# Experts of a two-layer decoder: the gate's products wait for the up weights' low parts by halves

## The chip, the cores and the metric

The program runs on one core of one Trainium2 chip. The metric is the device time of one execution in microseconds; the time of a kernel is the median of its runs.

## The reference

The reference is a decoder of two layers over 4 sequences of 512 tokens with 512 features in float32: self-attention, cross-attention and a mixture of experts, each behind a layer norm and added to its input. Only the routed experts matter here. For each token two experts are chosen, and for each chosen expert e

    h = silu(x @ Wgate[e]) * (x @ Wup[e])
    out += weight[e] * (h @ Wdown[e])

with 8 experts of 352 units in the first layer and 16 experts of 256 units in the second. A shared expert is added in both.

## The kernel before

Each mixture has three phases: a routing phase, `expert_phase`, and a shared phase. Every phase ends with a barrier of all engines, so that a phase that ends earlier lets the next one begin earlier.

The routing phase sorts the 4096 (token, expert) pairs into tiles of 128 slots that belong to one expert each, 39 tiles in the first layer and 47 in the second. `expert_phase` goes over these tiles in a software pipeline of depth 6, written out by hand for each engine as a function `step(st)`; `st.live(k)` says that the tile k steps back is worked on. One step works on several tiles at once, each at another stage.

All products are made of two-part float32 numbers: a matrix is split into a high part (a copy that is rounded to float32r) and a low part (the matrix less its high part), and one 128-deep product is three passes, high by high, high by low, low by high. A tile needs the gate's 12 products (4 chunks of the 512 features by three passes), 12 for up, and 9 (first layer) or 6 (second) for down.

What the engines do in one step, in their own order:

- **TensorE**: transposes h of the tile before (L3063) once h is there; the gate's 12 products of tile t (`products(st, 0, ...)`, the matmul at L3053); four transposes of x for tile t+1 (L3079); the 12 up products of tile t (L3053); the down products of tile t-1 (L3092).
- **ScalarE**: high part of hT for tile t-1 (L3010); high part of the first two chunks of the up weights of tile t+1 (L3002, through `split_half(0, ...)`); silu of tile t (L3022); high part of xT of tile t+1 (L3028); high part of the last two chunks of the up weights of t+1 (L3002); high part of the down weights of tile t (L3035); the copy of y of tile t-1 out of PSUM (L3041).
- **VectorE**: low part of hT of t-1 (L3114); low part of the first half of the up weights of t+1 (L3106); low part of xT of t+1 (L3125); h of tile t, the product of up and silu (L3132); low part of the second half of the up weights of t+1 (L3106). Gate and up weights of one expert lie side by side in the tile that is called up, so one half of it is two of the four chunks for both.
- **GpSimd**: the indirect DMA that gathers the x rows of a coming tile (L2989) and the low part of the down weights of tile t (L2995).
- **SyncE** issues the loads of indices (L2958), up weights (L2965) and down weights (L2972) and the store of y (L2976), each behind a wait for its buffer. The weight loads are conditional: they move bytes only for a tile whose expert is a new one.

The semaphore `up_lo_ready` is raised by one at each of VectorE's two low parts of the up weights, so it stands at 2t+1 after the first half of tile t and at 2t+2 after the second. SyncE waits for it too, before it loads the up weights of tile t+2 into the same buffer. In the kernel before, TensorE waits for

    pe.wait_ge(xT_lo_ready, t + 1)
    pe.wait_ge(up_lo_ready, 2 * t + 2)
    if not st.first(4):
        pe.wait_ge(h_ready, t)

ahead of the gate's first product. PSUM tiles of gate, up, h and x are single; weights, xT, h and hT have two buffers each.

Of the kernel before, what the change touches and what calls it, by code (L numbers as in the profile page):

```python
# [29 lines left out]
KD = D // P  # L30
# [36 lines left out]
def pipeline(e, n, depth, step, period=2):  # L67

    head = depth + period  # L70
    head += (n - head) % period
    assert n > head
    for s in range(head):
        step(Step(s, n, period))
    with e.Fori(0, (n - head) // period) as turn:
        for k in range(period):
            step(Step(head + k, n, period, turn))
    for s in range(n, n + depth):
        step(Step(s, n, period))
# [8 lines left out]
def three_passes(hi_a, lo_a, hi_b, lo_b):  # L88

    pairs = [(hi_a, hi_b)]  # L90
    if lo_b is not None:
        pairs.append((hi_a, lo_b))
    if lo_a is not None:
        pairs.append((lo_a, hi_b))
    return pairs

class Phase:
# [12 lines left out]
    def sem(self, name):  # L111
        self.sems.append(self.nc.alloc_semaphore(name=f"{self.name}_{name}"))
        return self.sems[-1]
# [2761 lines left out]
def expert_phase(nc, name, m, xn_dram, token_of_slot, plan_dram, w_up_dram, w_down_dram, y_out, ident_dram):  # L2875
# [13 lines left out]
    with ph.ctx:  # L2889
# [32 lines left out]
        up_lo_ready = sem("up_lo_ready")  # L2922
# [121 lines left out]
        @block.tensor  # L3044
        def _(pe):
            pe.wait_ge(consts_in, 32)

            def products(st, k, out, done):
                p = st.slot(4, 2)
                todo = [(u[:, c, :], w[:, c, k * U:(k + 1) * U]) for c in range(KD)  # L3050
                        for u, w in three_passes(xT_hi[p], xT_lo[p], up_hi[p], up_lo[p])]
                for n, (u, w) in enumerate(todo):
                    mm = pe.matmul(out[:, 0:U], u, w, start=n == 0, stop=n == len(todo) - 1)  # L3053
                mm.then_inc(done, 1)

            def step(st):
                if st.live(5):
                    t, p = st.item(5), st.slot(5, 2)
                    pe.wait_ge(h_ready, t + 1)
                    if not st.first(5):  # L3060
                        pe.wait_ge(hT_lo_ready, t)
                    for c in range(UC):
                        mm = pe.transpose(h_ps[:, c, :], h[p][:, c * P:(c + 1) * P], ident[:, :])  # L3063
                    mm.then_inc(h_ps_ready, 1)
                if st.live(4):
                    t, p = st.item(4), st.slot(4, 2)
                    pe.wait_ge(xT_lo_ready, t + 1)
                    pe.wait_ge(up_lo_ready, 2 * t + 2)
                    if not st.first(4):
                        pe.wait_ge(h_ready, t)  # L3070
                    products(st, 0, gate_ps, gate_ready)
                if st.live(3):
                    t, p = st.item(3), st.slot(3, 2)
                    q = st.slot(3, 4)
                    pe.wait_ge(gathered[q], 16 * st.uses(3, 4))
                    if not st.first(3):
                        pe.wait_ge(xT_lo_ready, t)
                    for c in range(KD):
                        mm = pe.transpose(x_ps[:, c, :], x[q][:, c * P:(c + 1) * P], ident[:, :])  # L3079
                    mm.then_inc(x_ps_ready, 1)  # L3080
                if st.live(4):
                    products(st, 1, up_ps, up_ready)
                if st.live(5):
                    t, p = st.item(5), st.slot(5, 2)
                    pe.wait_ge(hT_lo_ready, t + 1)
                    pe.wait_ge(dn_lo_ready, t + 1)
                    if st.reused(5, 2):
                        pe.wait_ge(y_ready, t - 1)
                    todo = [(u[:, c, :], w[:, c, :]) for c in range(UC)
                            for u, w in three_passes(hT_hi[p], hT_lo[p], dn_hi[p], dn_lo[p])]  # L3090
                    for n, (u, w) in enumerate(todo):
                        mm = pe.matmul(y_ps[p][:, :], u, w, start=n == 0, stop=n == len(todo) - 1)  # L3092
                    mm.then_inc(down_ready, 1)
            pipeline(pe, NTL, DEPTH, step, 4)

        @block.vector
# [516 lines left out]
```

## Time and profile before

| | |
|---|---|
| median of 3 runs | 2692.44 us (2690.57 to 2697.55) |
| the profiled execution's own time | 2683.98 us |
| its span, first to last instruction | 2682.5 us |
| mean granted TensorE clock | 0.906 |
| TensorE matmul busy | 2209.2 us, 82% |
| VectorE busy | 1752.1 us, 65% |
| ScalarE busy | 1219.9 us, 45% |
| GpSimd busy | 1138.3 us, 42% |

The busy shares are of the whole program. `expert_phase` runs from about 1120 to 1432 us (first layer) and from about 2315 to 2590 us (second layer). Times are from the span's start. In a row of the trace a number in square brackets is the time that the engine sat idle before the instruction, and behind the arrow stands what ended it.

### The profile page before, as it was taken

The numbers are of one execution on the slowest core, as the hardware profiler recorded it, in microseconds if no ns is written. First come the engines' busy times: TensorE is split into PE (matmuls) and PEld (weight loads), VectorE is DVE, ScalarE is ACT, GpSimd is POOL, SyncE is SP. The second block draws the span as 40 slices with busy tenths as digits, with TensorE's granted clock in tenths as the row PEclk, the third lists the DMA queues.
The fourth block names the chain that finished last, engine by engine and source line by source line (L and its number), as shares of the span: only waits on it lengthen the run. The fifth ranks groups of instructions, "written<-read, shape, count | busy, mean of one in ns | idle before, by whom it ended". The sixth has DMA issues, their size and how long they took to land. (4 is left out here: it accounts for less than half of the span.)

```text
span 2682.5 us, 40421 instructions
## 1 busy us (share of the span) xinstructions
PE 2209.2 (82%) x12020; PEld 1562.5 (58%) x12020; DVE 1752.1 (65%) x3139; ACT 1219.9 (45%) x1712; POOL 1138.3 (42%) x1010
## 2 busy tenths in 40 slices
PE   6769999958699939699997956599977969599989
PEld 5623333326466527588886845355456746488878
DVE  6558888827366774288885858666435865377755
ACT  2326777742333312178883224245522222388851
POOL 1235343332122245189994202122233433488862
PEclk9859999979899969899998978699968979899989
DMA  5552222227675441344434523434252231366555
GB/s 171 173 197 98 64 65 66 62 73 251 177 187 164 118 148 18 112 136 137 137 104 165 183 68 108 117 97 112 59 174 67 87 115 36 120 196 206 185 184 183
DMA packets 248378, 343.52 MB, mean 128 GB/s; under 512 B 59432, under 2 KB 140616, under 8 KB 244408
## 3 DMA queue, kind: packets, MB, share of 16 engines
q1 hardware_dynamic: 170472, 235.76, 28.4%
q0 software_dynamic: 35536, 85.20, 10.3%
q10 hardware_dynamic: 42240, 20.98, 2.6%
q8 instruction: 63, 1.03, 0.2%
q14 instruction: 67, 0.55, 0.1%
HBM read 341.43 MB, written 113.45 MB: 170 GB/s over the span
## 5 line engine op out<-in xcount | busy, mean ns | idle before, releaser
L1123 DVE TENSOR_REDUCE attn_neg_max<-attn_s_ps 128x1 f32<-128x512 f32 x512 | 322.7, 683 | 85.6 <-PE attn_s_ps L1067 85.1
L1030 ACT ACTIVATE attn_probs<-attn_st_ps 128x1024 f32<-128x1024 f32 x256 | 254.5, 1024 | 146.1 <-PE attn_st_ps L1048 145.2
L1067 PE MATMUL attn_s_ps<-attn_k_st,attn_q_st 48*128 48x512 f32 x512 | 207.6, 486 | 54.0 <-DMA attn_k_st<-kT_parts 32.8
L1067 PEld LDWEIGHTS attn_s_ps<-attn_k_st,attn_q_st 48*128 48x128 f32 x512 | 92.1, 199 | 222.3 <-DVE attn_neg_max L1123 173.1
L3106 DVE TENSOR_TENSOR ffn0experts_up_lo<-ffn0experts_up_raw,ffn0experts_up_hi 128x1408 fp32r<-128x1408 f32 x78 | 185.4, 2377 | 41.5 <-ACT ffn0experts_up_hi L3002 41.5
L2995 POOL TENSOR_TENSOR ffn0experts_dn_lo<-ffn0experts_dn_raw,ffn0experts_dn_hi 128x1536 fp32r<-128x1536 f32 x39 | 182.5, 4680 | 27.9 <-ACT ffn0experts_dn_hi L3035 27.9
L1643 DVE CUSTOM_DVE_ANT_0 attn_masked<-attn_s_ps,attn_mask 128x512 f32<-128x512 f32 (+3 forms) x256 | 120.8, 490 | 81.1 <-PE attn_s_ps L1581 78.9
L3106 DVE TENSOR_TENSOR ffn1experts_up_lo<-ffn1experts_up_raw,ffn1experts_up_hi 128x1024 fp32r<-128x1024 f32 x94 | 140.1, 1491 | 47.6 <-ACT ffn1experts_up_hi L3002 47.6
L1048 PE MATMUL attn_st_ps<-attn_q_st,attn_k_st 50*128 50x512 f32 x512 | 161.3, 461 | 1.3 <-ACT attn_probs L1030 0.7
L497 POOL TENSOR_TENSOR qkv_q_cos<-qkv_qkv,qkv_cos 128x640 f32<-128x640 f32 x32 | 52.0, 1627 | 249.5 <-ACT qkv_qkv L443 232.7
L2995 POOL TENSOR_TENSOR ffn1experts_dn_lo<-ffn1experts_dn_raw,ffn1experts_dn_hi 128x1024 fp32r<-128x1024 f32 x47 | 133.8, 2847 | 45.9 <-ACT ffn1experts_dn_hi L3035 45.9
L1551 ACT ACTIVATE attn_probs<-attn_st_ps 128x1024 f32<-128x1024 f32 (+3 forms) x128 | 89.8, 708 | 119.3 <-PE attn_st_ps L1568 118.4
L1086 PE MATMUL attn_o_ps<-attn_probs,attn_v 128*32 128x512 f32 x1024 | 141.6, 626 | 0.3
L1523 POOL TENSOR_SCALAR_AFFINE_SELECT attn_probs<-attn_probs 128x256 f32<-128x256 f32 x128 | 52.3, 408 | 173.5 <-ACT attn_probs L1551 173.4
L3002 ACT ACTIVATE ffn0experts_up_hi<-ffn0experts_up_raw 128x1408 fp32r<-128x1408 f32 x78 | 107.5, 1378 | 37.5 <-DMA ffn0experts_up_raw<-in_w_up 37.5
L1340 PE MATMUL cross_o_ps<-cross_probs,cross_v 128*128 128x512 f32 x256 | 121.1, 595 | 0.0
L1581 PE MATMUL attn_s_ps<-attn_k_st,attn_q_st 96*128 96x512 f32 (+3 forms) x256 | 102.2, 409 | 20.1 <-DMA attn_v<-v 15.0
L3002 ACT ACTIVATE ffn1experts_up_hi<-ffn1experts_up_raw 128x1024 fp32r<-128x1024 f32 x94 | 99.4, 1057 | 37.7 <-DMA ffn1experts_up_raw<-in_w_up 37.7
L1292 ACT ACTIVATE cross_probs<-cross_st_ps 128x1024 f32<-128x1024 f32 x64 | 65.7, 1026 | 105.0 <-PE cross_st_ps L1309 104.9
L1390 DVE TENSOR_REDUCE cross_neg_max<-cross_s_ps 128x1 f32<-128x512 f32 x128 | 82.0, 678 | 47.1 <-PE cross_s_ps L1324 47.0
L2989 POOL DMA_INDIRECT ffn0experts_x<-ffn_xn,ffn0experts_idx x39 | 80.2, 2057 | 54.0 <-DMA ffn0experts_idx<-ffn_token_of_slot 48.1
L1581 PEld LDWEIGHTS attn_s_ps<-attn_k_st,attn_q_st 96*128 96x128 f32 x256 | 52.2, 205 | 85.9 <-DVE attn_top L1643 53.7
(588 smaller groups left out, 6753.6 us busy)
## 6 DMA issues: line engine op xcount, KB each, us to landing
ffn0experts_up_raw<-in_w_up SPq DMA_DIRECT2D x39, 1408.0 KB
ffn1experts_up_raw<-in_w_up SPq DMA_DIRECT2D x47, 1024.0 KB
ffn0experts_dn_raw<-in_w_down SPq DMA_DIRECT2D x39, 768.0 KB
ffn1experts_dn_raw<-in_w_down SPq DMA_DIRECT2D x47, 512.0 KB
qT_parts<-qkv_qT_hi ACTq DMA_DIRECT2D x48, 256.0 KB
attn_q_st<-qT_parts SPq DMA_DIRECT2D x128, 96.0 KB
attn_q_st<-qT_parts SPq DMA_DIRECT2D x48, 256.0 KB, 3.6
ffn_y<-ffn1experts_y SPq DMA_DIRECT2D x47, 256.0 KB
```

What stands on the lines that cost most here:

```text
L1030: act.activation(probs[g][:, :, :], st_ps[g % 2][:, :, :], ACT.Exp, scale=scale).then_inc(exp_ready, 1)
L1048: mm = pe.matmul(st_ps[g % 2][:, r, :], k_st[p][half, kc * P:(kc + 1) * P], q_st[p][half, hp, :], start=True, stop=True)
L1067: pe.matmul(s1_ps[BANK[g]][:, :], q_st[p][half, hp, qt * P:(qt + 1) * P], k_st[p][half, :], start=True, stop=True).then_inc(s1_ready, 1)
L1086: mm = pe.matmul(o_ps[32 * h:32 * h + 32, :], v[p][:, kc, :], probs[2 * kc + h // 2][:, h % 2, :], start=kc == 0, stop=kc == KC - 1)
L1123: dve.tensor_reduce(neg_max[p % 2][:, col:col + 1], s1_ps[BANK[g]][:, :], AX.X, ALU.max, negate=True).then_inc(s1_read, 1)
L1340: mm = pe.matmul(o_ps[:, :], v[p][:, kc, :], probs[2 * st.slot(stage, 2) + g][:, b, :], start=kc == 0, stop=kc == KC - 1)
L1551: act.activation(probs[g][:, :, q0:S], st_ps[g % 2][:, :, q0:S], ACT.Exp, scale=scale).then_inc(exp_ready, 1)
L1581: pe.matmul(s1_ps[at % 2][:, 0:keys], q_st[p][0:ROWS, h, qt * P:(qt + 1) * P], k_st[p][0:ROWS, 0:keys], start=True, stop=True).then_inc(s1 ...
L1643: dve.tensor_tensor_reduce(masked[k % 2][:, 0:keys], s1_ps[place(t, n) % 2][:, 0:keys], mask[:, S - keys:S], 1.0, 3.0 * NEG, ALU.add, ALU. ...
L2995: pool.tensor_tensor(dn_lo[p][:, :, :], dn_raw[p][:, :, :], dn_hi[p][:, :, :].bitcast(F32), ALU.subtract).then_inc(dn_lo_ready, 1)
L3002: act.activation(hi[:, chunks, :], raw[:, chunks, :], ACT.Copy).then_inc(up_hi_ready, 1)
L3106: dve.tensor_tensor(lo[:, chunks, :], raw[:, chunks, :], hi[:, chunks, :].bitcast(F32), ALU.subtract).then_inc(up_lo_ready, 1)
```

## The change

The wait for both halves ahead of the gate goes away. Inside the gate's 12 products, the first waits for the first half (2t+1) and the seventh for the second half (2t+2). Products 1 to 6 use chunks 0 and 1 of the weights, which are the first half, and products 7 to 12 use chunks 2 and 3. The other waits ahead of the gate stay, and the up products have no wait of their own, as before.

```diff
             def products(st, k, out, done):
-                p = st.slot(4, 2)
+                t, p = st.item(4), st.slot(4, 2)
+                half = 3 * KD // 2
                 todo = [(u[:, c, :], w[:, c, k * U:(k + 1) * U]) for c in range(KD)
                         for u, w in three_passes(xT_hi[p], xT_lo[p], up_hi[p], up_lo[p])]
                 for n, (u, w) in enumerate(todo):
+                    if k == 0 and n % half == 0:
+                        pe.wait_ge(up_lo_ready, 2 * t + n // half + 1)
                     mm = pe.matmul(out[:, 0:U], u, w, start=n == 0, stop=n == len(todo) - 1)
                 mm.then_inc(done, 1)
...
                 if st.live(4):
                     t, p = st.item(4), st.slot(4, 2)
                     pe.wait_ge(xT_lo_ready, t + 1)
-                    pe.wait_ge(up_lo_ready, 2 * t + 2)
                     if not st.first(4):
                         pe.wait_ge(h_ready, t)
                     products(st, 0, gate_ps, gate_ready)
```

## Rows read from the trace of the kernel before

**Rows 1.** Busy time by stretch, the two expert phases: PE, PEld, DVE, ACT, POOL.

```profile
1120.00:1432.00 312.00, 273.74 (x1560) 245.86 (x1560) 244.72 (x197) 231.49 (x273) 262.76 (x78) 0.97 0.39 131
2315.00:2590.00 275.00, 245.83 (x1692) 219.08 (x1692) 200.62 (x235) 220.68 (x329) 210.91 (x94) 0.97 0.58 187
```

**Rows 2.** Instruction groups of these stretches: busy us, mean ns, idle before.

```profile
L3053 PE MATMUL ffn0experts_gate_ps<-ffn0experts_up_hi,ffn0experts_xT_hi 128*128 128x352 f32 x156 | 54.9, 352 | 21.9 <-DVE ffn0experts_up_lo L3106 16.7 <-issue 5.3
L3053 PE MATMUL ffn1experts_gate_ps<-ffn1experts_up_hi,ffn1experts_xT_hi 128*128 128x256 f32 x188 | 58.1, 309 | 15.8 <-DVE ffn1experts_up_lo L3106 12.8 <-issue 3.0
```

**Rows 3.** Timeline, first layer, one tile's step: start us, us, engine, line.

```profile
1255.00 4.75 POOL L2995 TENSOR_TENSOR ffn0experts_dn_lo<-ffn0experts_dn_raw,ffn0experts_dn_hi 128x1536 fp32r<-128x1536 f32 x1 [0.36 <-ACT ffn0experts_dn_hi L3035]
...
1258.04 3.20 DVE L3106 TENSOR_TENSOR ffn0experts_up_lo<-ffn0experts_up_raw,ffn0experts_up_hi 128x1408 fp32r<-128x1408 f32 x1 [0.71 <-ACT ffn0experts_up_hi L3002]
...
1259.89 2.18 POOL L2989 DMA_INDIRECT ffn0experts_x<-ffn_xn,ffn0experts_idx  x1
...
1260.86 1.48 ACT L3035 ACTIVATE ffn0experts_dn_hi<-ffn0experts_dn_raw 128x1536 fp32r<-128x1536 f32 x1
...
1261.15 0.68 DVE L3125 TENSOR_TENSOR ffn0experts_xT_lo<-ffn0experts_x_ps,ffn0experts_xT_hi 128x512 fp32r<-128x512 f32 x1
...
1261.76 0.51 DVE L3132 TENSOR_TENSOR ffn0experts_h<-ffn0experts_up_ps,ffn0experts_silu 128x352 f32<-128x352 f32 x1
...
1262.19 1.61 DVE L3106 TENSOR_TENSOR ffn0experts_up_lo<-ffn0experts_up_raw,ffn0experts_up_hi 128x1408 fp32r<-128x1408 f32 x1
...
1262.42 4.74 POOL L2995 TENSOR_TENSOR ffn0experts_dn_lo<-ffn0experts_dn_raw,ffn0experts_dn_hi 128x1536 fp32r<-128x1536 f32 x1 [0.35 <-ACT ffn0experts_dn_hi L3035]
...
1262.89 0.49 PE L3063 MATMUL ffn0experts_h_ps<-ffn0experts_ident,ffn0experts_h 128*128 128x128 f32 x3
...
1263.85 0.43 PE L3053 MATMUL ffn0experts_gate_ps<-ffn0experts_up_hi,ffn0experts_xT_hi 128*128 128x352 f32 x1 [0.47 <-DVE ffn0experts_up_lo L3106]
...
1265.37 3.27 DVE L3106 TENSOR_TENSOR ffn0experts_up_lo<-ffn0experts_up_raw,ffn0experts_up_hi 128x1408 fp32r<-128x1408 f32 x1 [0.71 <-ACT ffn0experts_up_hi L3002]
...
1265.88 0.60 PE L3079 MATMUL ffn0experts_x_ps<-ffn0experts_ident,ffn0experts_x 128*128 128x128 f32 x4
```

**Rows 4.** Instructions of single tiles: durations in ns, min/median/max.

```profile
L2995 POOL TENSOR_TENSOR ffn0experts_dn_lo<-ffn0experts_dn_raw,ffn0experts_dn_hi x39: 3468/4731/4747, 1144.5 to 1423.7; 128x1536 fp32r<-128x1536 f32 x39
L3106 DVE TENSOR_TENSOR ffn0experts_up_lo<-ffn0experts_up_raw,ffn0experts_up_hi x78: 1606/1620/3872, 1133.1 to 1417.8; 128x1408 fp32r<-128x1408 f32 x78
L2995 POOL TENSOR_TENSOR ffn1experts_dn_lo<-ffn1experts_dn_raw,ffn1experts_dn_hi x47: 2387/2862/2882, 2334.6 to 2583.7; 128x1024 fp32r<-128x1024 f32 x47
```

**Rows 5.** Timeline, second layer, one tile's step.

```profile
2436.95 1.21 DVE L3106 TENSOR_TENSOR ffn1experts_up_lo<-ffn1experts_up_raw,ffn1experts_up_hi 128x1024 fp32r<-128x1024 f32 x1
2437.54 2.88 POOL L2995 TENSOR_TENSOR ffn1experts_dn_lo<-ffn1experts_dn_raw,ffn1experts_dn_hi 128x1024 fp32r<-128x1024 f32 x1 [0.60 <-ACT ffn1experts_dn_hi L3035]
...
2439.73 1.78 DVE L3106 TENSOR_TENSOR ffn1experts_up_lo<-ffn1experts_up_raw,ffn1experts_up_hi 128x1024 fp32r<-128x1024 f32 x1 [0.52 <-ACT ffn1experts_up_hi L3002]
...
2440.58 1.77 POOL L2989 DMA_INDIRECT ffn1experts_x<-ffn_xn,ffn1experts_idx  x1 [0.16 <-issue]
...
2441.83 1.05 ACT L3035 ACTIVATE ffn1experts_dn_hi<-ffn1experts_dn_raw 128x1024 fp32r<-128x1024 f32 x1
...
2442.36 1.21 DVE L3106 TENSOR_TENSOR ffn1experts_up_lo<-ffn1experts_up_raw,ffn1experts_up_hi 128x1024 fp32r<-128x1024 f32 x1
...
2443.62 0.38 PE L3053 MATMUL ffn1experts_gate_ps<-ffn1experts_up_hi,ffn1experts_xT_hi 128*128 128x256 f32 x1 [0.23 <-DVE ffn1experts_up_lo L3106]
...
2445.15 0.60 PE L3079 MATMUL ffn1experts_x_ps<-ffn1experts_ident,ffn1experts_x 128*128 128x128 f32 x4
```

**Rows 6.** Timeline, GpSimd at the first phase's start: its second gather, just behind its first.

```profile
1126.52 0.97 POOL L2989 DMA_INDIRECT ffn0experts_x<-ffn_xn,ffn0experts_idx  x1 [0.30 <-issue]
```

**Rows 7.** Timeline, ScalarE, the first tile's silu.

```profile
1140.70 0.47 ACT L3022 ACTIVATE ffn0experts_silu<-ffn0experts_gate_ps 128x352 f32<-128x352 f32 x1 [0.77 <-PE ffn0experts_gate_ps L3053]
```

**Rows 8.** Timeline, GpSimd, one of the first phase's last tiles.

```profile
1410.67 4.72 POOL L2995 TENSOR_TENSOR ffn0experts_dn_lo<-ffn0experts_dn_raw,ffn0experts_dn_hi 128x1536 fp32r<-128x1536 f32 x1 [2.69 <-ACT ffn0experts_dn_hi L3035]
```

## The prediction, made before the changed kernel was run

> **What bounds the kernel now.** I read three views. First, busy times of the two expert phases [rows 1]: in the first, TensorE is busy 274 of 312 us, GpSimd 263, VectorE 245; in the second 246, 211 and 201 of 275. TensorE looks like the bound, with the others close. Second, the groups [rows 2]: TensorE sat idle 21.9 us ahead of the first phase's gates and 15.8 us ahead of the second's, mostly until VectorE's low part was ready. That is what the change goes at.
>
> Third, the timeline of one tile, which decides [rows 3]. A step repeats every 7.42 us (dn_lo starts at 1255.00 and 1262.42). I call VectorE's low part of the first weight half "first low", of the second half "second low", and GpSimd's low part of the down weights "dn_lo". The first low of 1258.04 lasts 3.20 us, though the same instruction lasts 1.61 at 1262.19, and its shortest is 1.606 [rows 4]. Beside the long one GpSimd runs dn_lo, which ends at 1259.75; the first low ends at 1261.24, 1.49 later. So it got nowhere while dn_lo ran. It holds the other way too: dn_lo of 1262.42 meets the second low, which ends at 1263.80, and ends itself at 1267.16, 3.36 us after that; alone it needs 3.47 [rows 4]. Next, the first low of 1265.37 ends at 1268.64, again 1.48 behind dn_lo. The two engines take turns.
>
> From this comes a closed ring without an idle moment: second low 1.61 us; then dn_lo, 3.36; then the first low, 1.48; then the low part of xT and h back to back on VectorE, until the next second low, 0.95 (1261.24 to 1262.19). Sum 7.40, the period. In the second phase [rows 5]: second low 1.21 (ends 2438.16), dn_lo 2.26 (2440.42), first low 1.09 (2441.51), xT and h 0.85 (2442.36), sum 5.41; the next second low starts 2442.36 - 2436.95 = 5.41 later. Neither ring holds a TensorE instruction. TensorE's waits of 0.47 us [rows 3] and 0.23 us [rows 5] per tile are slack of an engine that is faster than the ring.
>
> The Trainium skill (SBUF — State Buffer, "Who interferes with whom") says the same of the pair: a VectorE instruction with two SBUF inputs and a GpSimd instruction that reads SBUF exclude each other for a whole instruction, by who comes first.
>
> **What the change does, part by part.**
>
> *The first six products start early.* They wait for the first low of their tile, which ended at 1261.24, and for h. TensorE ends its transposes of h at 1263.38 (1262.89 + 0.49) and could go on at once instead of at 1263.85: 0.47 us earlier. The whole gate takes 2.03 us (1263.85 to 1265.88), half of it 1.0. As TensorE alone needs 7.42 - 0.47 = 6.95 us a tile, it moves ahead over some tiles until the seventh product waits for the second low: the gate then ends at 1263.85 + 1.0 instead of 1265.88, 1.0 us earlier. This is the most it can get, and the idle time moves to two places: ahead of the h transposes, which can't start before h ends at 1262.27 (they start at 1262.89 now), and ahead of the seventh product. In the second phase the gate takes 1.53 (2443.62 to 2445.15), so it gains at most 0.76.
>
> *What follows from that.* Silu, xT, the high parts and y move ahead by the same 1.0 and 0.76 us on ScalarE. None of them is awaited in the ring: VectorE has no idle time ahead of xT, h or second low [rows 3]. The high part of the down weights ends at 1262.34 now and sets dn_lo off at 1262.42; but dn_lo is then held by the second low until 1263.80. Being ready sooner gives nothing, as long as it is still behind the second low. Ring and period stay. Steady gain: 0.
>
> *The waits themselves.* One wait per tile more, 86 in all. Of the price the trace shows the first product behind a wait, 0.43 us [rows 3] against a mean of 0.35 [rows 2]. Below is nothing, above some 0.1 us a tile, 9 us. I take nothing: 0.47 and 0.23 us of slack cover it. Without the cover it would be those 9 us. SyncE waits for the same semaphore, but its value and time don't change, nor does any DMA; a weight load that is late now stays as late, since it is issued behind the second low.
>
> *Head of each phase.* Here there is no ring yet. The first gate starts up to 1.6 us sooner (without the second low), but silu behind it had waited only 0.77 us [rows 7], since the next tile's high part is ahead of it on ScalarE. So 0.8 us come through in the first phase. I take 0.8 for the second too: together -1.6 us; bounds 0 and -3.2 (both gates' full 1.6).
>
> *Tail.* Behind the last second low only half a gate is left, -1.0 and -0.76 us. But for the last tiles there are no gathers on GpSimd: it stood idle 2.69 us before dn_lo at 1410.67 [rows 8], waiting for the high part. One us sooner, dn_lo gets ahead of the second low, which by the pattern of rows 3 starts 0.23 us before it. That turns the order round and costs about 1.6 us (worked out below) once or twice. I take -0.4 us for both tails together; bounds -1.8 and +3.2.
>
> **Sum.** 0 - 1.6 - 0.4 = -2.0 us. The profiled execution took 2683.98 us, with 1.5 us around its span, and would take 2682.0. It is 8.5 us (0.3%) under the median of 2692.44, to which I apply the same difference: 2690.4 us.
>
> **The rivals.**
>
> *A: TensorE is the bound after all.* If dn_lo, freed earlier, starts the ring earlier too, the waits vanish from the period: 38 x 0.47 + 46 x 0.23 = 28 us, with head and tail 30, less up to 9 for restarts: 2662 to 2671. For it speaks only that TensorE is busiest [rows 1]. Against it: the ring's sums meet the periods to 0.02 us, and VectorE has no gap in it that TensorE ends. Chance 0.07.
>
> *B: GpSimd gets ahead of the second low, and the kernel is slower.* Price: dn_lo alone lasts 3.47. If it starts at about 1262.2, the second low waits until 1265.7 and ends at 1267.3 instead of 1263.8. The gate's second half then ends at 1268.3; transposes of x 0.5 (0.60 [rows 3], in part under the next products), twelve up products 1.9 (about as the gate's) and h 0.5 bring the next second low to 1271.2 instead of 1262.19 + 7.41 = 1269.6: 1.6 us lost. That tile is late on TensorE and ScalarE, so VectorE is first again in the next; it could happen in every second tile at most. In the first phase alone 19 x 1.6 = 30 us: 2721; in one tile of five, and both phases, 17 x 1.6 = 27 us, nearly as much. The point that decides: when GpSimd is ready. The high part will be ready at 1261.3, so the gather decides. It ends at 1262.07; behind it come 0.14 us (the gap from dn_lo's end 1259.75 to the gather) or 0.30 (from a gather to the next instruction [rows 6]), so dn_lo at 1262.21 to 1262.37, against the second low at 1262.19. In the second phase the gather ends at 2442.35, so 2442.49 to 2442.65 against 2442.36. Both ends of the gather and of the turn hang on the first low's end, so they move together. VectorE wins in all of it, but by little: chance 0.11.
>
> The gather itself shows why it is so late: 2.18 us beside the first low, 0.83 us behind whose end it is done, but 0.97 alone [rows 3, 6]. The Trainium skill (same page and section) infers that a tensor_tensor leaves descriptor generation alone. By that rule the gather would end at 1260.86, and GpSimd, ready at 1261.4 with the high part, would get its turn first: rival B in full. The trace speaks against it, so it adds nothing to B beyond its 0.11.
>
> *C: the wait does not let the products go early.* If the seventh product's wait held up the whole queue from the first on, TensorE would keep its 0.47 us: no difference at all, 2692.4. Chance 0.04, within "no change".
>
> **How the numbers follow.** My forecast, a ring that stays, has 0.78; its own range is 2692.4 less 5 (heads and tails at their best) to plus 3.2: 2687 to 2696. A 0.07, B 0.11, C 0.04. About 0.3%, 8 us, is what a measurement of this kernel can tell from no change. The runs shown reach from 2690.57 to 2697.55, so I widen the range to 2683 to 2699; the rest of A and B lies outside. Faster by over 0.3%: 0.09 (A, and a forecast with a lucky head). Slower by over 0.3%: 0.10. Within: 0.81.
>
> **What would show it.** Right: the period stays 7.41 and 5.41 us; the gate starts about 1 us ahead of the second low's end; TensorE's idle time ahead of gates falls but reappears before the h transposes (behind h) and before the seventh product; the gap between gather and dn_lo on GpSimd shrinks from 0.35 and 0.60; dn_lo still starts behind the second low and grows longer by what it is ready sooner. Wrong: a period near 6.95 and 5.18 (A); dn_lo of 3.47 us in mid-phase ahead of second lows of over 4 us (B); the gate's first product still behind the second low (C).

## The result, and the profile after

The changed kernel is slower: median 2770.52 us (2752.66 to 2788.28, 4 runs) beside 2692.51 us of the kernel before on the same chip (2690.57 to 2697.55, 4 runs). The ratio is 1.0284, 95% interval 1.024 to 1.0327. I had forecast 2690.4 us, with a range of 2683 to 2699, and gave this outcome, rival B, a chance of 0.11. The profiled execution took 2762.06 us, its span 2760.6 us.

First, where the time lies. The tile rows of the gate's silu give the start of the first and the last tile (count, min/median/max ns, first to last start). Of the kernel before:

```profile
L3022 ACT ACTIVATE ffn0experts_silu<-ffn0experts_gate_ps x39: 464/464/467, 1140.7 to 1421.7; 128x352 f32<-128x352 f32 x39
L3022 ACT ACTIVATE ffn1experts_silu<-ffn1experts_gate_ps x47: 366/384/385, 2331.5 to 2582.3; 128x256 f32<-128x256 f32 x47
```

and of the changed kernel:

```profile
L3022 ACT ACTIVATE ffn0experts_silu<-ffn0experts_gate_ps x39: 443/464/467, 1141.7 to 1462.1; 128x352 f32<-128x352 f32 x39
L3022 ACT ACTIVATE ffn1experts_silu<-ffn1experts_gate_ps x47: 363/383/388, 2372.5 to 2661.4; 128x256 f32<-128x256 f32 x47
```

The first stretch grew from 281.0 to 320.4 us, the second from 250.8 to 288.9: 39.4 + 38.1 = 77.5 us, and the medians differ by 78.0. All of the loss is in the tiles of the two expert phases. I call these two stretches the silu spans below.

Second, the stretches of both phases, as in [rows 1]:

```profile
1120.00:1472.00 352.00, 287.36 (x1560) 259.42 (x1560) 263.56 (x197) 231.97 (x273) 236.95 (x78) 0.92 0.35 116
2362.00:2672.00 310.00, 263.30 (x1692) 235.51 (x1692) 234.16 (x235) 219.16 (x329) 208.40 (x92) 0.92 0.51 166
```

```profile
L2995 POOL TENSOR_TENSOR ffn0experts_dn_lo<-ffn0experts_dn_raw,ffn0experts_dn_hi x39: 3453/4057/4923, 1145.4 to 1464.1; 128x1536 fp32r<-128x1536 f32 x39
L3108 DVE TENSOR_TENSOR ffn0experts_up_lo<-ffn0experts_up_raw,ffn0experts_up_hi x78: 1607/1620/4864, 1135.0 to 1459.0; 128x1408 fp32r<-128x1408 f32 x78
```

The median of dn_lo fell from 4.73 to 4.06 us, and the longest low of the up weights rose from 3.87 to 4.86. Third, the timeline of the first layer, five ends of a second low in a row:

```profile
1259.95 1.48 ACT L3035 ACTIVATE ffn0experts_dn_hi<-ffn0experts_dn_raw 128x1536 fp32r<-128x1536 f32 x1
...
1261.33 1.61 DVE L3108 TENSOR_TENSOR ffn0experts_up_lo<-ffn0experts_up_raw,ffn0experts_up_hi 128x1408 fp32r<-128x1408 f32 x1
...
1261.51 4.80 POOL L2995 TENSOR_TENSOR ffn0experts_dn_lo<-ffn0experts_dn_raw,ffn0experts_dn_hi 128x1536 fp32r<-128x1536 f32 x1 [0.30 <-ACT ffn0experts_dn_hi L3035]
...
1266.46 2.17 POOL L2989 DMA_INDIRECT ffn0experts_x<-ffn_xn,ffn0experts_idx  x1
...
1266.64 1.48 ACT L3035 ACTIVATE ffn0experts_dn_hi<-ffn0experts_dn_raw 128x1536 fp32r<-128x1536 f32 x1
...
1268.64 3.46 POOL L2995 TENSOR_TENSOR ffn0experts_dn_lo<-ffn0experts_dn_raw,ffn0experts_dn_hi 128x1536 fp32r<-128x1536 f32 x1
...
1268.75 4.85 DVE L3108 TENSOR_TENSOR ffn0experts_up_lo<-ffn0experts_up_raw,ffn0experts_up_hi 128x1408 fp32r<-128x1408 f32 x1
...
1273.65 0.43 PE L3056 MATMUL ffn0experts_gate_ps<-ffn0experts_up_hi,ffn0experts_xT_hi 128*128 128x352 f32 x1 [3.11 <-DVE ffn0experts_up_lo L3108]
...
1278.80 3.51 POOL L2995 TENSOR_TENSOR ffn0experts_dn_lo<-ffn0experts_dn_raw,ffn0experts_dn_hi 128x1536 fp32r<-128x1536 f32 x1 [4.37 <-ACT ffn0experts_dn_hi L3035]
...
1278.99 0.52 DVE L3134 TENSOR_TENSOR ffn0experts_h<-ffn0experts_up_ps,ffn0experts_silu 128x352 f32<-128x352 f32 x1 [2.18 <-PE ffn0experts_up_ps L3056]
...
1279.43 4.35 DVE L3108 TENSOR_TENSOR ffn0experts_up_lo<-ffn0experts_up_raw,ffn0experts_up_hi 128x1408 fp32r<-128x1408 f32 x1
...
1287.94 1.61 DVE L3108 TENSOR_TENSOR ffn0experts_up_lo<-ffn0experts_up_raw,ffn0experts_up_hi 128x1408 fp32r<-128x1408 f32 x1
...
1288.86 4.06 POOL L2995 TENSOR_TENSOR ffn0experts_dn_lo<-ffn0experts_dn_raw,ffn0experts_dn_hi 128x1536 fp32r<-128x1536 f32 x1 [4.24 <-ACT ffn0experts_dn_hi L3035]
```

I call a tile turned when its dn_lo gets ahead of the second low, and a turn what happens there. The rows show four things.

- *The last tile in the old order.* The high part of the down weights starts at 1259.95 and ends at 1261.43, and dn_lo follows it at 1261.51, 0.18 us behind the second low. VectorE has its turn.
- *The turn.* One tile later the high part ends at 1268.12, early enough not to count; the gather alone decides. It ends at 1268.63, and dn_lo starts at 1268.64, in 0.01 us. The second low has its start at 1268.75, and is 0.11 us too late: dn_lo now takes its undisturbed 3.46 us, and the second low ends at 1273.60 instead of some 1270.4. The seventh product waits 3.11 us for it.
- *A second turn.* The delay comes back by another way. VectorE's h waits 2.18 us for the up products, which are late; the high part stands on ScalarE behind silu, and so waits for the gate's products but not for the up products. It is done at 1278.72, so dn_lo starts at 1278.80, ahead of h, with no gather in play. The second low at 1279.43 is locked out again.
- *Recovery.* Then two tiles follow in the old order, and it starts over. The second lows end at 1262.94, 1273.60, 1283.78, 1289.55 and 1296.97, so the periods are 10.66, 10.18, 5.77 and 7.42 us: 34.0 for four tiles, where four old periods make 29.7 us. These two turns cost 4.4 us.

Not every turn brings a second one. Here is one later in the same phase:

```profile
1394.80 3.46 POOL L2995 TENSOR_TENSOR ffn0experts_dn_lo<-ffn0experts_dn_raw,ffn0experts_dn_hi 128x1536 fp32r<-128x1536 f32 x1
...
1394.89 4.85 DVE L3108 TENSOR_TENSOR ffn0experts_up_lo<-ffn0experts_up_raw,ffn0experts_up_hi 128x1408 fp32r<-128x1408 f32 x1
...
1399.80 0.43 PE L3056 MATMUL ffn0experts_gate_ps<-ffn0experts_up_hi,ffn0experts_xT_hi 128*128 128x352 f32 x1 [3.25 <-DVE ffn0experts_up_lo L3108]
...
1403.91 1.61 DVE L3108 TENSOR_TENSOR ffn0experts_up_lo<-ffn0experts_up_raw,ffn0experts_up_hi 128x1408 fp32r<-128x1408 f32 x1
...
1404.83 4.06 POOL L2995 TENSOR_TENSOR ffn0experts_dn_lo<-ffn0experts_dn_raw,ffn0experts_dn_hi 128x1536 fp32r<-128x1536 f32 x1 [4.25 <-ACT ffn0experts_dn_hi L3035]
```

The next second low starts 1403.91 - 1394.89 = 9.02 us later, 1.6 us more than a period, and 0.92 us ahead of dn_lo, so VectorE is first again. The difference is in the twelve up products, here behind a wait of 3.25 us and there behind one of 3.11 (the granted clock is the third number from the end):

```profile
1275.10:1278.80 3.70, 3.70 (x16) 3.70 (x14) 1.19 (x2) 3.52 (x4) 0.00 (x0) 0.54 0.45 142
1401.22:1403.37 2.15, 2.15 (x16) 2.15 (x15) 1.22 (x2) 2.15 (x4) 0.00 (x0) 1.00 0.78 202
```

They took 3.70 us at a granted clock of 0.54, and 2.15 us at 1.00. An estimate from these rows: with the 1.55 us less, the h of 1278.99 would have started at 1277.44 and the second low behind it at 1277.88, 0.92 us ahead of the dn_lo of 1278.80. By this estimate the second turn comes from the lower clock, and the other tiles of the first phase agree. Ten of them are turned by the gather. Behind four of them the up products took 2.15 to 2.23 us, and no second turn followed; behind the other six they took 3.5 to 3.7 us, and one did (once two). These 17 turned tiles account for the loss: the four single turns for 6.5 us, five pairs for 23.0, the three in a row for 10.3. The sum is 39.8 us, beside 39.4 measured.

The second layer has a closer finish still. The gather ends at 2456.72, and both engines stamp their start at 2456.74:

```profile
2454.95 1.77 POOL L2989 DMA_INDIRECT ffn1experts_x<-ffn_xn,ffn1experts_idx  x1
...
2456.74 2.38 POOL L2995 TENSOR_TENSOR ffn1experts_dn_lo<-ffn1experts_dn_raw,ffn1experts_dn_hi 128x1024 fp32r<-128x1024 f32 x1
...
2456.74 3.47 DVE L3108 TENSOR_TENSOR ffn1experts_up_lo<-ffn1experts_up_raw,ffn1experts_up_hi 128x1024 fp32r<-128x1024 f32 x1
```

GpSimd gets the turn. There 12 tiles are turned in this way, and one near the end by the high part. Six more follow behind these 13, where the up products were slowest (2.6 to 2.9 us, 1.7 at full clock). So 19 of 46 steps are turned, 2.0 us lost for each; a turn with up products at full clock costs 1.4 us (h of 2456.41 and 2463.21: 6.80 less 5.41).

### The profile page after: what moved, and what is told of

It reads as the page before. It is cut to its first block and busy times, and to the rows that moved or that the text cites. A ratio compares the mean times of both kernels' runs of the same rounds, so it can differ in the third digit from the quotient of the medians.

```text
span 2760.6 us, 40485 instructions
## 1 busy us (share of the span) xinstructions
PE 2239.9 (81%) x12020; PEld 1590.6 (58%) x12020; DVE 1806.5 (65%) x3139; ACT 1218.2 (44%) x1712; POOL 1111.8 (40%) x1010
## 5 line engine op out<-in xcount | busy, mean ns | idle before, releaser
L3108 DVE TENSOR_TENSOR ffn0experts_up_lo<-ffn0experts_up_raw,ffn0experts_up_hi 128x1408 fp32r<-128x1408 f32 x78 | 204.2, 2617 | 30.0 <-ACT ffn0experts_up_hi L3002 30.0
L3108 DVE TENSOR_TENSOR ffn1experts_up_lo<-ffn1experts_up_raw,ffn1experts_up_hi 128x1024 fp32r<-128x1024 f32 x94 | 173.5, 1846 | 32.7 <-ACT ffn1experts_up_hi L3002 32.7
L2995 POOL TENSOR_TENSOR ffn0experts_dn_lo<-ffn0experts_dn_raw,ffn0experts_dn_hi 128x1536 fp32r<-128x1536 f32 x39 | 156.3, 4009 | 92.5 <-ACT ffn0experts_dn_hi L3035 92.3
```

Of the source, the lines that this page charges most:

```text
L2995: pool.tensor_tensor(dn_lo[p][:, :, :], dn_raw[p][:, :, :], dn_hi[p][:, :, :].bitcast(F32), ALU.subtract).then_inc(dn_lo_ready, 1)
L3108: dve.tensor_tensor(lo[:, chunks, :], raw[:, chunks, :], hi[:, chunks, :].bitcast(F32), ALU.subtract).then_inc(up_lo_ready, 1)
```

## The experiments

Experiments 1 to 4 ran on one chip (before: 2701.31 us, 25 runs), 5 to 7 on another (before: 2689.74 us, 11 runs). Ratios are against those.

### 1. The changed kernel, with dn_lo held behind h

```diff
                     pool.wait_ge(dn_hi_ready, t + 1)
                     if st.reused(4, 2):
                         pool.wait_ge(down_ready, t - 1)
+                    pool.wait_ge(h_ready, t + 1)
```

> The changed kernel, with one wait more on GpSimd: dn_lo of tile t also waits for h of tile t, which VectorE computes just ahead of the second low, so GpSimd can't get its turn before the second low. Theory 1 (the 78 us are the turns in which dn_lo gets ahead of the second low): no such turn is left, the periods are 7.41 and 5.41 us again, TensorE is 1.0 and 0.76 us ahead, 2688 to 2692 us. Theory 2 (the wait inside the twelve products, or TensorE's restarts behind it, cost the time): nothing changes against the changed kernel, about 2770 us.

Measured: 2694.45 us (2683.27 to 2702.12, 10 runs), ratio 0.9969 (0.9942 to 0.9997). The silu spans are 280.7 and 253.5 us, beside 281.0 and 250.8 before. The loss is gone with one wait that fixes the order. The expectation of 2688 to 2692 us was for the first chip; beside the 2701.31 of this one the kernel is 6.9 us lower, where 0 to 4 were expected, but experiment 2, in which no product goes early, comes out as low. The early products do run. The timeline shows the old ring:

```profile
1302.11 1.61 DVE L3109 TENSOR_TENSOR ffn0experts_up_lo<-ffn0experts_up_raw,ffn0experts_up_hi 128x1408 fp32r<-128x1408 f32 x1
...
1302.36 4.73 POOL L2996 TENSOR_TENSOR ffn0experts_dn_lo<-ffn0experts_dn_raw,ffn0experts_dn_hi 128x1536 fp32r<-128x1536 f32 x1 [0.37 <-DVE ffn0experts_h L3135]
...
1304.62 3.95 DVE L3109 TENSOR_TENSOR ffn0experts_up_lo<-ffn0experts_up_raw,ffn0experts_up_hi 128x1408 fp32r<-128x1408 f32 x1 [0.43 <-ACT ffn0experts_up_hi L3003]
...
1309.53 1.61 DVE L3109 TENSOR_TENSOR ffn0experts_up_lo<-ffn0experts_up_raw,ffn0experts_up_hi 128x1408 fp32r<-128x1408 f32 x1
...
1309.74 0.55 PE L3067 MATMUL ffn0experts_h_ps<-ffn0experts_ident,ffn0experts_h 128*128 128x128 f32 x3 [0.22 <-DVE ffn0experts_h L3135]
```

The period is 1309.53 - 1302.11 = 7.42 us. The first low of 1304.62 is ready earlier than it was and lasts longer, 3.95 us, since it still ends 1.48 behind dn_lo (1307.09 to 1308.57). And the waits of 1150 to 1430 us (total, times, longest) show where TensorE's idle time went:

```profile
PEld ffn0experts_h_ps L3067 <- DVE ffn0experts_h L3135: 15.9, 30, 0.6
PEld ffn0experts_gate_ps L3057 <- DVE ffn0experts_up_lo L3109: 10.5, 37, 0.3
```

### 2. The changed kernel, with the old wait put back ahead of it

```diff
                     pe.wait_ge(xT_lo_ready, t + 1)
+                    pe.wait_ge(up_lo_ready, 2 * t + 2)
```

The two waits inside the gate stay, and never block.

> The changed kernel with the old wait for both halves put back ahead of the gate, so that the two waits inside the products are there but always met. Theory 1: as the kernel before, 2690 to 2694 us. Theory 2: the two waits inside cost what they cost in the changed kernel, about 2770 us.

Measured: 2693.36 us (2682.53 to 2701.82, 10 runs), ratio 0.9965 (0.9938 to 0.9992); silu spans 281.0 and 253.1 us. The waits themselves cost nothing that can be measured. The time is also within 1.1 us of experiment 1: with the order held, products that start early and products that don't take the same time. Why both experiments stand 7 to 8 us under the kernel before of this chip is not shown: their silu spans are no shorter than those of the kernel before on the first chip, and of this chip there is no trace of that kernel.

### 3 and 4. One early product, and three

```diff
-                half = 3 * KD // 2
...
-                    if k == 0 and n % half == 0:
-                        pe.wait_ge(up_lo_ready, 2 * t + n // half + 1)
+                    if k == 0 and n in (0, 1):
+                        pe.wait_ge(up_lo_ready, 2 * t + (n > 0) + 1)
```

Experiment 4 has (0, 3) in place of (0, 1).

> As the changed kernel, but the wait for the second half stands ahead of the second product, so only one product goes early. Theory 1: the high part of the down weights is ready 0.16 us sooner in the first layer (dn_lo at 1262.26 in the tile of rows 3, still 0.07 behind the second low) and 0.12 sooner in the second (0.48 behind). The order stays in nearly all tiles: 2690 to 2696 us. Theory 2: a wait inside the products as in the changed kernel, so most of the 78 us: over 2740 us.

> The wait for the second half ahead of the fourth product: three go early. Theory 1: in the first layer the high part is 0.47 us sooner, so the gather decides when GpSimd is free, and with the gap of 0.02 us seen in the changed kernel dn_lo starts 0.1 ahead of the second low: turned order, about 39 us as in the changed kernel. In the second layer 0.38 us sooner leaves dn_lo 0.22 behind the second low: order kept, period 5.41. Sum about 2730 us, with all of the loss in the first layer. Theory 2: the loss doesn't depend on how many go early, about 2770 us, in both layers.

Experiment 3 measured 2697.83 us (2689.15 to 2704.68, 10 runs), ratio 0.9981 (0.9953 to 1.001). No tile turns. Its timeline:

```profile
1304.64 1.61 DVE L3107 TENSOR_TENSOR ffn0experts_up_lo<-ffn0experts_up_raw,ffn0experts_up_hi 128x1408 fp32r<-128x1408 f32 x1
...
1304.73 4.89 POOL L2995 TENSOR_TENSOR ffn0experts_dn_lo<-ffn0experts_dn_raw,ffn0experts_dn_hi 128x1536 fp32r<-128x1536 f32 x1 [0.21 <-ACT ffn0experts_dn_hi L3035]
```

Here dn_lo is 0.09 us behind the second low, down from 0.23 before, and is still set off by the high part (0.21 us behind the gather's end). VectorE wins, and the period is 7.41. So 0.09 us behind is enough for VectorE. In the traces of the changed kernel and of experiments 3 and 4 every tile in which dn_lo is 0.03 us or more behind goes to VectorE, and every tile in which it is that much ahead goes to GpSimd.

Experiment 4 measured 2766.23 us (2753.09 to 2771.65, 4 runs), ratio 1.0231 (1.0173 to 1.0289). Its silu rows:

```profile
L3022 ACT ACTIVATE ffn0experts_silu<-ffn0experts_gate_ps x39: 464/464/467, 1141.1 to 1492.1; 128x352 f32<-128x352 f32 x39
L3022 ACT ACTIVATE ffn1experts_silu<-ffn1experts_gate_ps x47: 363/384/387, 2395.7 to 2651.3; 128x256 f32<-128x256 f32 x47
```

The edge lies between one early product and three. At the edge itself both outcomes occur: in the second layer of the changed kernel GpSimd had the turn at equal stamps, here VectorE has it though dn_lo is stamped 0.02 us earlier:

```profile
1255.15 4.99 POOL L2995 TENSOR_TENSOR ffn0experts_dn_lo<-ffn0experts_dn_raw,ffn0experts_dn_hi 128x1536 fp32r<-128x1536 f32 x1 [6.44 <-ACT ffn0experts_dn_hi L3035]
...
1255.17 1.61 DVE L3107 TENSOR_TENSOR ffn0experts_up_lo<-ffn0experts_up_raw,ffn0experts_up_hi 128x1408 fp32r<-128x1408 f32 x1
```

The place of the loss is as expected: the first layer loses 70 us (351.0 against 281.0), the second 4.8 with one turned tile. The size is not: I had expected 39 as in the changed kernel. With three early products nine are left behind a late second low instead of six, and the granted clock of 1150 to 1400 us is 0.87, against 0.93 in the changed kernel:

```profile
1150.00:1400.00 250.00, 212.77 (x1088) 193.91 (x1087) 185.79 (x138) 161.36 (x190) 173.87 (x56) 0.87 0.34 110
```

Eleven tiles of the first layer are turned by the gather, and behind every one of them the up products are slow, 2.9 to 3.3 us; in the changed kernel it was six of ten. How much of the extra 31 us the clock and the longer rest of the gate have each was not separated.

### 5 and 6. No contention: dn_lo on VectorE, behind the second low

```diff
# GpSimd's block
-                    pool.wait_ge(dn_hi_ready, t + 1)
-                    if st.reused(4, 2):
-                        pool.wait_ge(down_ready, t - 1)
-                    pool.tensor_tensor(dn_lo[p]..., dn_raw[p]..., dn_hi[p]..., ALU.subtract).then_inc(dn_lo_ready, 1)
...
# VectorE's block
                     split_half(1, t, up_lo[p], up_raw[p], up_hi[p])
+                if st.live(4):
+                    t, p = st.item(4), st.slot(4, 2)
+                    dve.wait_ge(dn_hi_ready, t + 1)
+                    if st.reused(4, 2):
+                        dve.wait_ge(down_ready, t - 1)
+                    dve.tensor_tensor(dn_lo[p]..., dn_raw[p]..., dn_hi[p]..., ALU.subtract).then_inc(dn_lo_ready, 1)
```

Experiment 5 does this to the kernel before, 6 to the changed one.

> The kernel before, with dn_lo moved from GpSimd to VectorE, behind the second low. VectorE does such work at 1.61 us for 1408 columns, so 1.7 us a tile in the first phase and 1.2 in the second, and GpSimd is left with the gathers alone: no more turns. Theory 1 (the ring of turns sets the period): VectorE's own work is 1.61 x 2 + 1.7 + 0.56 + 0.68 + 0.51 = 6.7 us a tile, TensorE's 6.95 becomes the bound: period 6.95 to 7.1 in the first phase, 5.2 in the second, some 27 us saved in all: ratio 0.988 to 0.994. If instead TensorE's waits for VectorE set the period, 1.7 us more on VectorE ahead of each first low make it longer: about 7.9 and over 6, ratio over 1.01.

> The changed kernel with the same move of dn_lo to VectorE. Theory 1: with no turns to lose, the change does no harm: as e5 or up to 3 us below it, ratio 0.987 to 0.994. Theory 2 (early products cost by themselves): slower than e5 by tens of us.

Experiment 5 measured 2660.14 us (2653.36 to 2666.7, 6 runs), ratio 0.9877 (0.9845 to 0.9909), silu spans 258.5 and 246.3. The 30 us saved are close to the 27 expected, with mean periods of 6.80 us (expected 6.95 to 7.1) and 5.35 (expected 5.2). Experiment 6 measured 2644.7 us (2635.41 to 2655.66, 6 runs), ratio 0.983 (0.9795 to 0.9865), silu spans 253.3 and 231.6. **It beats both kernels**, by 45 us the one before. And here the change pays: from 5 to 6 the silu spans lose 5.2 + 14.7 = 19.9 us in the profiles, and the medians 15.4 us, where I had expected 3 at most. (The profile of 5 is its slowest run and that of 6 its fastest, and the runs of the two overlap by 2 us, so the size is rough.) Most of it is in the second layer, where experiment 5 still has this wait (2330 to 2530 us) and experiment 6 has it no more:

```profile
PEld ffn1experts_gate_ps L3047 <- DVE ffn1experts_up_lo L3100: 13.3, 33, 0.9
```

The timeline of experiment 6:

```profile
1302.35 1.61 DVE L3102 TENSOR_TENSOR ffn0experts_up_lo<-ffn0experts_up_raw,ffn0experts_up_hi 128x1408 fp32r<-128x1408 f32 x1
...
1302.50 2.30 POOL L2989 DMA_INDIRECT ffn0experts_x<-ffn_xn,ffn0experts_idx  x1 [4.50 <-DMA ffn0experts_idx<-ffn_token_of_slot]
...
1303.88 1.75 DVE L3137 TENSOR_TENSOR ffn0experts_dn_lo<-ffn0experts_dn_raw,ffn0experts_dn_hi 128x1536 fp32r<-128x1536 f32 x1
...
1306.20 1.63 DVE L3102 TENSOR_TENSOR ffn0experts_up_lo<-ffn0experts_up_raw,ffn0experts_up_hi 128x1408 fp32r<-128x1408 f32 x1
...
1308.94 1.61 DVE L3102 TENSOR_TENSOR ffn0experts_up_lo<-ffn0experts_up_raw,ffn0experts_up_hi 128x1408 fp32r<-128x1408 f32 x1
```

The subtraction takes VectorE 1.75 us where GpSimd needs 3.47, no low lasts more than 1.63, and the period is 1308.94 - 1302.35 = 6.59 us. VectorE and TensorE are now both near full (240 and 250 of 250 us):

```profile
1150.00:1400.00 250.00, 249.98 (x1495) 232.64 (x1494) 240.14 (x225) 219.44 (x262) 47.83 (x34) 1.00 0.43 138
```

### 7. The kernel before, with the order turned in every tile

```diff
+                    if st.live(4):
+                        dve.wait_ge(dn_lo_ready, t)
                     split_half(1, t, up_lo[p], up_raw[p], up_hi[p])
```

The second low of a tile waits for the tile before's dn_lo, which runs ahead of it on GpSimd.

> The kernel before with TensorE's waits untouched; only VectorE's second low of tile t now waits for dn_lo of tile t-1, so that GpSimd has its turn first in every tile. Theory 1: the turned order alone costs, without any early product. Ring in the first phase: second low 1.4, gate 2.0, then on ScalarE silu, xT, second high part 2.4 and high part of the down weights 1.5, dn_lo 3.5: 10.8 us a tile in place of 7.41; in the second 1.1 + 1.5 + 2.1 + 1.05 + 2.4 = 8.2 in place of 5.41. Sum (3.4 x 38) + (2.8 x 46) = 258 us: about 2950. Theory 2: the order of the turns matters little, under 2720.

Measured: 3093.75 us (3087.18 to 3100.31, 2 runs), ratio 1.1492 (1.1431 to 1.1553). The direction and the places are right: silu spans 501.8 and 432.2 us. The size, 3093.75 against about 2950, is not: the mean periods are 13.2 and 9.4 us, where I had expected 10.8 and 8.2. The stretches (clock 0.77 and 0.86) and the gate's group show that the products, which are in this ring, are dearer than I had taken them:

```profile
1150.00:1650.00 500.00, 346.26 (x1506) 318.62 (x1505) 185.42 (x190) 223.98 (x264) 174.19 (x73) 0.77 0.22 70
2570.00:2990.00 420.00, 282.19 (x1605) 258.53 (x1606) 171.86 (x223) 208.24 (x311) 153.77 (x88) 0.86 0.36 108
```

```profile
L3053 PE MATMUL ffn0experts_gate_ps<-ffn0experts_up_hi,ffn0experts_xT_hi 128*128 128x352 f32 x150 | 78.8, 526 | 153.0 <-DVE ffn0experts_up_lo L3106 113.0 <-issue 40.0
```

A product takes 526 ns on average, 352 before [rows 2], at a mean granted clock of 0.77 between the levels of 1.2 and 2.4 GHz. The turned order puts TensorE into the ring, and there its own clock counts. The experiment forces the order in every tile, so it shows that a turned order costs time without any early product, and not what a single turn costs.

## Why the prediction was wrong

**The ring of two engines that exclude each other** was right. Its terms added up to 7.40 us, and experiment 1 has a period of 7.42; experiments 5 and 6 break the ring by taking one member away, and only then does the period fall. That TensorE is not the bound (against rival A) follows from experiments 1 and 2: its first products start earlier, and the time doesn't move. The "6.95 us a tile" that TensorE was to need was too much, though: experiment 6 has a period of 6.59.

**The waits at nothing** was right (experiment 2).

**The steady gain of 0** was right of the ring as the prediction had it (experiment 1), down to where the idle time goes: ahead of the h transposes, 15.9 us, and of the seventh product, 10.5. It was no forecast of the changed kernel, whose ring doesn't stay: the prediction made the steady gain 0 "as long as it is still behind the second low", and dn_lo wasn't.

**The step that failed is rival B's deciding point: "behind it come 0.14 us (the gap from dn_lo's end 1259.75 to the gather) or 0.30 (from a gather to the next instruction [rows 6])".** Both are gaps ahead of a gather. The one asked for was from a gather to a dn_lo whose inputs were ready, and the trace of before had none: each dn_lo was set off by the high part [rows 3, 5]. Measured in the changed kernel, it is 0.01 to 0.03 us. With it dn_lo would have come out at 1262.08 to 1262.10, ahead of the second low at 1262.19, and in the second layer at 2442.36 to 2442.38, level with the second low of 2442.36; B would have been the forecast. The 0.30 is a gap from one gather to the next, and says nothing of a tensor_tensor behind a gather. I called two measured values the bounds of an unmeasured one, and gave it no lower end; an unknown gap reaches down to 0. The margin was 0.02 to 0.18 us, the error 0.11 to 0.29.

**"Both ends of the gather and of the turn hang on the first low's end, so they move together"** was right, and it speaks for the flip as much as against it: a small lead of the wrong engine comes back in cycle after cycle. A chance of 0.11 was too low for a margin of 0.02 us.

**B's size** was off by a term that it left out, TensorE's clock. "1.6 us lost" for a turn is what a turn costs at full clock (9.02 less 7.42 in the first phase; 1.4 in the second), and there "VectorE is first again in the next" came true as well. But B took "twelve up products 1.9" as in the old timeline, where TensorE waits 0.47 us a tile. Behind the waits of about 3 us they took 3.5 to 3.7 us in six cases of ten, which made the turn dearer and turned the next tile too. The 23 turns that follow on no other (10 and 13) would have cost 10 x 1.6 + 13 x 1.4 = 34 us at full clock, an estimate from these rows, near B's 27 to 30 for 17 to 19 turns; the other 43 of the 77.5 us stand where the up products were slow, with 13 further turns. B had it "In the first phase alone" or "in one tile of five", and measured it is both phases and 36 turns in 84 steps.

**The rule of the Trainium skill** that I weighed (SBUF — State Buffer, "Who interferes with whom": a tensor_tensor leaves descriptor generation alone) would have given "rival B in full", and B came. It came by another link, though: the trace contradicts it in every stretched gather. In experiment 6 (timeline above) the gather of 1302.50 starts 0.15 us behind the low of 1302.35, which ends at 1303.96. It lasts 2.30 us and ends 0.84 behind the low; ten microseconds later it takes 0.95:

```profile
1312.37 0.95 POOL L2989 DMA_INDIRECT ffn0experts_x<-ffn_xn,ffn0experts_idx  x1 [7.58 <-DMA ffn0experts_idx<-ffn_token_of_slot]
```

There VectorE is on hT_lo, one of whose inputs is in PSUM. And not every gather beside a low is stretched. In experiment 7 both start as good as together, and the gather takes 0.96 us:

```profile
1302.55 1.68 DVE L3106 TENSOR_TENSOR ffn0experts_up_lo<-ffn0experts_up_raw,ffn0experts_up_hi 128x1408 fp32r<-128x1408 f32 x1 [3.78 <-ACT ffn0experts_up_hi L3002]
1302.57 0.96 POOL L2989 DMA_INDIRECT ffn0experts_x<-ffn_xn,ffn0experts_idx  x1
```

Here it is the low that is a little longer, 1.68 us instead of 1.61. The kept traces of all nine kernels show what decides: the order again. Gathers that start 0 to 0.03 us behind a subtraction of VectorE's with both inputs in SBUF last 0.95 to 0.97 us (61 of 62 in the expert phases; the other one had started within an earlier subtraction). All 559 that start 0.05 us or more behind it, with at least 0.2 us of it left, end 0.81 to 0.86 us behind its end. So the rule is contradicted as a general one: a gather that comes second waits.

**Heads.** From the first low to the first silu it was 1140.70 - 1133.08 = 7.62 us before, and 1141.66 - 1135.03 = 6.63 after: 1.0 us gained in the first phase, 0.8 expected. In the second phase it was 2331.53 - 2323.82 = 7.71 us before and 2372.51 - 2365.89 = 6.62 after, 1.1 us gained. Of the tails the timeline shows one thing: near the end of the second phase a tile without a gather is turned, as the prediction had it for the tails (dn_lo at 2650.39, second low at 2650.51).

## What to carry to other kernels

Where two engines take turns at one resource, the order in which they arrive is part of the schedule, and the margin between them is a number to be read before anything upstream is made faster: here 0.23 us stood between the old kernel and one 2.8% slower. When a change frees one of the two, first give the new gap between its instructions a lower end of 0; if the order can flip inside the bounds, flipping is a main case and not a tail. Then pin the order with a semaphore (experiment 1), or better, take the contention away: moving the slow engine's share to the fast one turned the same change from +78 into part of -45 us. And when a turn makes TensorE wait, price the products behind the wait at both of its clock levels: here, by the estimate above, over half of the loss stood there.

## What the hardware showed that I had not expected

- From the end of an indirect DMA to a waiting, ready tensor_tensor GpSimd needs 0.01 to 0.03 us; from tensor_tensor to indirect DMA 0.12 to 0.17, from one indirect DMA to the next 0.30 [rows 6] or 0.31.
- With a lead of 0.03 us or more either engine had the turn. Within 0.02 us both outcomes occur: GpSimd had it at equal stamps (2456.74), VectorE with dn_lo stamped 0.02 us earlier (1255.15 and 1255.17 in experiment 4). The Trainium skill (SBUF — State Buffer, "Who interferes with whom") says that issue order decides who blocks. The leads of 0.03 us and more agree with it; which of the two issued first inside 0.02 us the stamps don't tell.
- The mean granted clock of these stretches was 0.97 before, 0.92 in the changed kernel, 0.87 in experiment 4 and 0.77 in experiment 7, where TensorE waits longest. Behind waits of much the same length it could go either way: the up products behind a wait of 3.11 us ran at 0.54, those behind one of 3.25 us at 1.00. So a loss that looks like pure waiting can also make the work behind it longer.
